# Six-layer transformer stack: first job's loads first, later set-up work, three PSUM banks for the last job's experts, new nominal times

### Which function is being tuned?

```python
x = _layernorm(x + _L0_attn_ref(x, ...))             # 16 heads of 8, causal, shaped; values are x itself
x = _layernorm(x + _L0_xattn_ref(x, ctx, ctx, ...))  # 16 heads of 8, keys and values from ctx
x = _layernorm(x + _L0_ffn_ref(x, ...))              # ternary weights, 8-bit rows, depthwise conv of 3 taps, silu
x = _layernorm(x + _L1_attn_ref(x, ...))             # one head of 128, rotary
x = _layernorm(x + _L1_xattn_ref(x, ctx, ctx, ...))  # 16 heads of 8
x = _layernorm(x + _L1_ffn_ref(x, ...))              # one head of 128, then 8 experts:
# in the last layer, after its attention x = x + a:
gates = softmax(x @ Wg + bg)                                  # 8 gates
hmid = relu(einsum('bsh,ehd->bsed', x, W1) + b1)              # 8 experts, 128 -> 512
eout = einsum('bsed,edh->bseh', hmid, W2) + b2                # 512 -> 128
return x + einsum('bse,bseh->bsh', gates, eout)
```

### Which lines change?

1. Loads. The SyncE queue issues job 0's five loads ahead of the 960 KB of later weights, which were first before; ScalarE's queue issues the first five weight matrices ahead of the constants. Loads of `xT` and `cT` have a semaphore of their own, and the first projection waits for these and no longer for the other three loads.
2. Set-up. The ternary weights, the conv taps and the experts' weights are worked out at later nominal times (`prepare`).
3. The last job's experts. `up` goes round three banks (`pZ` and stream 0's `pS` and `pT`), and `down` alternates between `pY` and stream 0's `pG` from expert to expert.
4. Nominal times. `WHEN`, `START`, `EXPERTS_AFTER` and `UNIT` have new values, partly one for each job. The distance from job to job stays 74.05.

```diff
-LOADS = 5
+LOADS = 3
-LEAD = 20.0
-CYCLE = 148.1
-OFFSET = 74.05
-STRETCH = 1.35
+START = [21.2, 95.25, 169.3, 243.35, 317.4, 391.45, 465.5, 539.55]
+STRETCH = [1.35] * JOBS
+EXPERTS_AFTER = [1.5, 1.3, -1.0, 1.1, 1.5, 1.4, 1.2, 12.9]
+UNIT = [1.43, 1.44, 1.44, 1.44, 1.43, 1.43, 1.44, 0.41]
+SETUP = 1.473
-EXPERTS_AFTER = 1.5
-UNIT = 1.43
-TURN = GATES + (UNITS + LAG) * UNIT + 7.0
-WHEN = {"keys": 0.0, "values": -18.6, "spread0": 4.6, "mha0": 6.5, "k2": 17.8, "ln0": 20.1, "x1": 22.0,
-        "spread1": 24.7, "mha1": 27.4, "o1": 40.3, "y1": 41.3, "ln1": 41.3, "quantise": 44.1, "xq": 46.2,
-        "conv": 51.6, "ln2": 57.0, "x3": 64.7, "rope": 64.0, "sha0": 67.3, "ln3": 72.7, "x4": 75.1,
-        "spread2": 77.1, "mha2": 78.6, "o2": 92.4, "y2": 93.3, "ln4": 94.6, "x5": 96.2, "sha1": 98.5,
-        "x6": 105.9, "end": 108.0}
+WHEN = {"keys": 0.0, "values": -4.1, "spread0": 4.9, "mha0": 6.5, "k2": 19.1, "ln0": 20.1, "x1": 23.3,
+        "spread1": 26.5, "mha1": 27.6, "o1": 40.6, "y1": 42.2, "ln1": 42.4, "quantise": 44.0, "xq": 46.2,
+        "conv": 51.4, "ln2": 62.5, "x3": 64.7, "rope": 64.0, "sha0": 67.1, "ln3": 71.9, "x4": 74.5, "spread2": 77.2,
+        "mha2": 78.5, "o2": 92.0, "y2": 93.2, "ln4": 94.0, "x5": 96.6, "sha1": 98.5, "x6": 106.1, "end": 108.0}
...
+def prepare(t):
+    return 20.0 + (t - 20.0) * SETUP
...
 def setup_sync(nc, sp, k, ins):
-    yield 0.5
+    yield 2.0
     sp.dma_start(k.wp[:, EARLY * P:], ins["wp"][:, EARLY * P:]).then_inc(k.w_rest_in, 16)
-    yield 13.0
+    yield 7.0
     sp.dma_start(w1, ins["w1c"]).then_inc(k.ternary_in, 16)
...
-    yield 15.0
+    yield 8.0
     for tap in range(2):
...
-    yield 45.0
+    yield prepare(65.0)
...
-        yield 50.0 + 4.0 * piece
+        yield prepare(70.0 + 6.0 * piece)
...
 def setup_scalar(nc, act, k, ins):
     yield 0.0
+    act.dma_start(k.wp[:, 0:EARLY * P], ins["wp"][:, 0:EARLY * P]).then_inc(k.w_in, 16)
     act.dma_start(k.consts[:], ins["consts"]).then_inc(k.consts_in, 16)
-    act.dma_start(k.wp[:, 0:EARLY * P], ins["wp"][:, 0:EARLY * P]).then_inc(k.w_in, 16)
...
 def setup_vector(nc, dve, k):
-    yield 20.0
+    yield prepare(40.0)
     dve.wait_ge(k.ternary_in, 32)
...
-    yield 25.0
+    yield prepare(44.0)
...
-    yield 35.0
+    yield prepare(55.0)
     dve.wait_ge(k.conv_in, 16 * 4)
...
 def job_sync(nc, sp, k, J, ins):
-        sp.dma_start(toks(k.xT[:], s), ins["xT"][:, lo:lo + ST]).then_inc(k.loaded[s], 16)
-        sp.dma_start(toks(k.cT[:], s), ins["cT"][:, lo:lo + ST]).then_inc(k.loaded[s], 16)
+        sp.dma_start(toks(k.xT[:], s), ins["xT"][:, lo:lo + ST]).then_inc(k.loaded_T[s], 16)
+        sp.dma_start(toks(k.cT[:], s), ins["cT"][:, lo:lo + ST]).then_inc(k.loaded_T[s], 16)
...
 def job_tensor(nc, pe, k, J):
     yield J.at("keys")
-    pe.wait_ge(k.loaded[s], 16 * LOADS * J.times(1, 1))
+    pe.wait_ge(k.loaded_T[s], 32 * J.times(1, 1))
...
     project("k0", k.xT, S_[:, 0:ST])
+    pe.wait_ge(k.loaded[s], 16 * LOADS * J.times(1, 1))
+    if J.n == 0:
+        pe.wait_ge(k.consts_in, 16)
...
+def tail(J):
+    return J.n == JOBS - 1
+
+def up_banks(J):
+    return 3 if tail(J) else 1
+
+def up_bank(k, J, n):
+    return (k.pZ[:, 0:ST], bank_s(k, 0)[:, 0:ST], bank_t(k, 0)[:, 0:ST])[n % up_banks(J)]
+
+def down_bank(k, J, e=0):
+    return bank_g(k, 0)[:, 0:ST] if tail(J) and e % 2 else k.pY[:, 0:ST]
...
 def experts_tensor(nc, pe, k, J):
-        else:
-            pe.wait_ge(k.up_read, first)
-        bank = up_bank(k)
+        if n >= up_banks(J):
+            pe.wait_ge(k.up_read, first - up_banks(J) + 1)
+        bank = up_bank(k, J, n)
...
-        if j == 0 and e:
-            pe.wait_ge(k.y_scaled, EXPERTS * J.n + e)
+        if j == 0 and e > tail(J):
+            pe.wait_ge(k.y_scaled, EXPERTS * J.n + e - tail(J))
...
     yield J.then(0.2)
+    if tail(J):
+        pe.wait_ge(k.lo_done[0], J.split("x6"))
     pe.wait_ge(k.lo_done[s], J.split("x6"))
```

More of the change, by code:

```diff
@@ L87, in __init__, with then @@
         self.n, self.s, self.c = n, n % 2, n // 2
-        self.start = LEAD + self.c * CYCLE + self.s * OFFSET
-        self.experts = self.at("end") + EXPERTS_AFTER
+        self.start = START[n]
+        self.experts = self.at("end") + EXPERTS_AFTER[n]
         if before is not None:
-            self.experts = max(self.experts, before.experts + TURN)
+            self.experts = max(self.experts, before.then(GATES + 7.0, UNITS + LAG))
     def at(self, place, after=0.0):
-        return self.start + STRETCH * (WHEN[place] + after)
-    def then(self, after):
-        return self.experts + after
+        return self.start + STRETCH[self.n] * (WHEN[place] + after)
+    def then(self, after, units=0):
+        return self.experts + after + units * UNIT[self.n]
     def filled(self, name):
@@ L318, in allocate @@
     k.loaded = sems("loaded")
+    k.loaded_T = sems("loaded_T")
     k.base_a = sems("base_a")
@@ L510, in setup_sync @@
     sp.dma_start(k.stage[:, 1], ins["conv"][2 * HIDDEN:3 * HIDDEN].partition_broadcast(P)).then_inc(k.conv_in, 16)
-    yield 15.5
+    yield 14.0
     sp.wait_ge(k.set_act, 4)
     sp.dma_start(k.stage[0:1, 2], ins["convb"]).then_inc(k.conv_in, 16)
-    yield 45.0
+    yield prepare(65.0)
     sp.wait_ge(k.tap_lo, 3)
@@ L534, in setup_tensor @@
     yield 0.0
-    pe.wait_ge(k.consts_in, 16)
     pe.wait_ge(k.w_in, 16)
-    yield 22.0
+    yield prepare(41.5)
     pe.wait_ge(k.set_pool, 1)
@@ L550, in setup_scalar @@
     act.dma_start(k.stage[:, 2:4].rearrange("p a b -> p (a b)"), ins["spread_q"]).then_inc(k.spread_in, 16)
-    yield 3.0
+    yield 11.0
     act.wait_ge(k.small_in, 32)
@@ L556, in setup_scalar @@
     nc.scalar.copy(k.blockb[:], k.const("block")).then_inc(k.set_act, 1)
-    yield 4.0
+    yield 12.0
     act.wait_ge(k.spread_in, 16)
@@ L561, in setup_scalar @@
     for tap in range(3):
-        yield 29.0 + 3.0 * tap
+        yield prepare(48.0 + 3.0 * tap)
         act.wait_ge(k.tap, tap + 1)
         nc.scalar.copy(k.w1c[:, tap, 0, :], k.tap_out[tap]).then_inc(k.tap_hi, 1)
-    yield 48.0
+    yield prepare(68.0)
     act.wait_ge(k.moe_in, 16 * 3)
@@ L570, in setup_scalar @@
     for piece in range(PIECES):
-        yield 56.0 + 4.0 * piece
+        yield prepare(76.0 + 6.0 * piece)
         src, hi, _ = piece_views(k, piece)
@@ L594, in setup_gpsimd @@
     taps = [conv[:, 0:HIDDEN], conv[:, HIDDEN:2 * HIDDEN], k.stage[:, 1]]
-    yield 27.0
+    yield prepare(46.0)
     pool.wait_ge(k.w1_ternary, 1)
@@ L600, in setup_gpsimd @@
     for tap in range(3):
-        yield 32.0 + 3.0 * tap
+        yield prepare(51.0 + 3.0 * tap)
         pool.wait_ge(k.tap_hi, tap + 1)
@@ L605, in setup_gpsimd @@
     for piece in range(PIECES):
-        yield 57.0 + 4.0 * piece
+        yield prepare(77.0 + 6.0 * piece)
         src, hi, lo = piece_views(k, piece)
@@ L627, in setup_vector @@
     V.tensor_reduce(k.ws[:, 1:2], w2, AX_X, ALU.add, apply_absolute_value=True).then_inc(k.w_abs, 1)
-    yield 23.0
+    yield prepare(42.0)
     dve.wait_ge(k.w_pe, 1)
@@ L640, in setup_vector @@
     V.tensor_scalar(w1, w1, MAGIC, -1.0, ALU.subtract, ALU.max).then_inc(k.w_abs, 1)
-    yield 26.0
+    yield prepare(45.0)
     dve.wait_ge(k.w_abs, 7)
@@ L658, in setup_vector @@
     V.tensor_tensor(k.convb[32:33, :], cb, k.convb[0:1, :], ALU.subtract).then_inc(k.w_abs, 1)
-    yield 49.0
+    yield prepare(69.0)
     dve.wait_ge(k.set_act, 5)
@@ L697, in job_sync @@
     else:
-        yield J.at("sha1", 3.0) - CYCLE
+        yield Job(J.n - 2).at("sha1", 3.0)
         sp.wait_ge(k.s_v[s], J.times(8, 0))
@@ L1082, in job_scalar @@
     yield J.at("keys", 0.5)
-    if J.c == 0:
-        act.wait_ge(k.loaded[s], 16 * LOADS)
     act.wait_ge(k.bank_filled[s], J.filled("mc"))
@@ L1088, in job_scalar @@
     act.wait_ge(k.bank_filled[s], J.filled("p0"))
+    if J.n == 0:
+        act.wait_ge(k.small_in, 32)
     hi("k1")
@@ L1092, in job_scalar @@
     if J.c == 0:
+        act.wait_ge(k.loaded[s], 16 * LOADS)
         act.wait_ge(k.set_pool, 11)
@@ L1509, in unit, with up_at @@
     return n // (EB + 1), n % (EB + 1)
-def up_at(J, n):
-    return J.then(GATES + n * UNIT)
+def up_at(J, n, after=0.0):
+    return J.then(GATES + after, n)
 def is_block(n):
     return 0 <= n < UNITS and n % (EB + 1) < EB
[L1521 to L1531, removed]
+def tail(J):
[6 more added lines that the diff above has]
+    return bank_g(k, 0)[:, 0:ST] if tail(J) and e % 2 else k.pY[:, 0:ST]
 def experts_tensor(nc, pe, k, J):
@@ L1565, in down @@
             pe.wait_ge(k.acc_init, J.n + 1)
-        if j == 0 and e:
-            pe.wait_ge(k.y_scaled, EXPERTS * J.n + e)
+        if j == 0 and e > tail(J):
+            pe.wait_ge(k.y_scaled, EXPERTS * J.n + e - tail(J))
         cols = slice((EB * e + j) * P, (EB * e + j + 1) * P)
-        nc.tensor.matmul(down_bank(k), k.w2e[:, cols], k.hh[:, e % 2, j, :], start=(j == 0), stop=(j == EB - 1)
```

(39 more changed lines are left out.)

### Where does the old version spend its time?

The page is one execution under the profiler, slowest core; times in us unless marked ns, Lnnn a source line. Parts: engine busy times, 40 slices in busy tenths (PEclk is TensorE's granted clock), DMA queues, the critical chain, the costliest instruction groups (busy, mean ns, idle before and its releaser), DMA issues.

```text
span 769.3 us, 14434 instructions
## 1 busy us (share of the span) xinstructions
PE 629.9 (82%) x5234; PEld 417.7 (54%) x5234; DVE 529.2 (69%) x1429; ACT 401.0 (52%) x906; POOL 141.4 (18%) x193
## 2 busy tenths in 40 slices
PE   2545576678999899999998999899989998888685
PEld 2223244445666566657665767576656664555342
DVE  4744576848787888787878787878788777453201
ACT  2324233526665656565665566556656564454242
POOL 6312201010202120211211122112120212111111
PEclk9655678869999999999999999999999999999698
DMA  9234010011001200020003000300030000000000
GB/s 262 69 106 141 29 26 29 1 35 56 29 2 35 62 19 12 16 82 2 29 1 96 2 29 1 96 1 29 3 89 9 29 2 7 1 1 1 8 0 8
DMA packets 35945, 28.01 MB, mean 36 GB/s; under 512 B 3801, under 2 KB 32481, under 8 KB 35874
## 3 DMA queue, kind: packets, MB, share of 16 engines
q1 hardware_dynamic: 35154, 25.65, 11.2%
q10 hardware_dynamic: 720, 1.44, 0.6%
HBM read 19.73 MB, written 7.34 MB: 35 GB/s over the span
## 4 chain that ended last, share of the span: by engine, by line
PE 56%; DVE 19%; ACT 12%; issue 5%; POOL 5%; DMA 1%; SPq 0%; POOLq 0%; ACTq 0%; DVEq 0%
PE pY L1569 12%; PE pS L727 7%; PE pT L802 6%; PE pT L727 5%; PE pG L817 4%; PE pZ L1539 4%; PE pS L791 3%; ACT hh L1625 3%; DVE x L1290 3%; PE pZ L1541 3%; PE pZ L1540 3%; PE pG L727 2%; POOL rstd L1478 2%; DVE pt L1222 2%; PE pG L765 2%
## 5 line engine op out<-in xcount | busy, mean ns | idle before, releaser
L1569 PE MATMUL pY<-hh,w2e 128*128 128x256 f32 x512 | 162.9, 401 | 0.0
L1625 ACT ACTIVATE hh<-pZ,cols 128x256 f32<-128x256 f32 x256 | 121.4, 474 | 75.9 <-PE pZ L1541 75.6
L1720 POOL TENSOR_TENSOR acc<-acc,ym 128x256 f32<-128x256 f32 x64 | 47.2, 737 | 314.9 <-DVE ym L1683 314.9
L1036 ACT CAST pt<-pT 128x512 f16<-128x512 f32 x96 | 56.1, 585 | 64.1 <-PE pT L802 64.1
L1539 PE MATMUL pZ<-x6h,w1e 128*128 128x256 f16 x256 | 72.1, 282 | 19.0 <-ACT hh L1625 15.7
L1569 PEld LDWEIGHTS pY<-hh,w2e 128*128 128x128 f32 x512 | 79.0, 193 | 11.7 <-issue 3.8
L1207 DVE TENSOR_REDUCE mx<-pS 128x8 f32<-128x512 f32 x96 | 66.0, 688 | 24.4 <-PE pS L791 24.1
L1222 DVE TENSOR_TENSOR pt<-pT,pt 128x512 f16<-128x512 f32 x96 | 65.5, 683 | 18.5 <-ACT pt L1036 18.0
L817 PE MATMUL pG<-vb,pt 128*64 128x36 f16 x768 | 54.8, 192 | 20.8 <-DVE pt L1222 13.1
L1541 PE MATMUL pZ<-x6h,w1e 128*128 128x256 f16 x256 | 70.9, 277 | 0.0
L1540 PE MATMUL pZ<-x6h,w1e 128*128 128x256 f16 x256 | 70.8, 277 | 0.0
(11 more groups left out here) (204 smaller groups left out, 1183.2 us busy)
## 6 DMA issues: line engine op xcount, KB each, us to landing
k_scratch<-kh SPq DMA_DIRECT2D x48, 128.0 KB, 1.8
ks<-k_scratch SPq DMA_DIRECT2D x96, 64.0 KB, 2.0
sx<-in_x SPq DMA_DIRECT2D x16, 128.0 KB, 3.0
stage<-in_w1e SPq DMA_DIRECT2D x8, 256.0 KB, 3.5
w2e<-in_w2e SPq DMA_DIRECT2D x8, 256.0 KB, 4.5
xT<-in_xT SPq DMA_DIRECT2D x8, 128.0 KB, 2.3
cT<-in_cT SPq DMA_DIRECT2D x8, 128.0 KB, 2.5
x<-in_x SPq DMA_DIRECT2D x8, 128.0 KB, 2.6
```

Of the source, the lines that this page charges most:

```text
L1569: nc.tensor.matmul(down_bank(k), k.w2e[:, cols], k.hh[:, e % 2, j, :], start=(j == 0), stop=(j == EB - 1)).then_inc(k.down_b, 1)
L1625: nc.scalar.activation(k.hh[:, e % 2, j, :], up_bank(k), ACT.Relu, bias=k.cols[:, B1COL + b:B1COL + b + 1]).then_inc(k.up_read, 1)
```

### What were the times without the change?

| | |
|---|---|
| median of 3 runs | 771.83 us |
| profiled execution, its own time | 771.1 us |
| its span in the trace | 769.3 us |
| mean granted TensorE clock | 0.918 |
| busy share PE, VectorE, ScalarE, GpSimd | 82%, 69%, 52%, 18% |

### Faster or slower?

The kernel now needs 2.6% less time.

The kernel after takes 754.82 us (median of four runs, 750.58 to 755.46) against 772.49 us (771.61 to 775.64), 17.7 us less. The ratio on record is 0.974 with a 95% interval of 0.9714 to 0.9766; the quotient of the two medians is 0.977, a little above that interval, so differences of one or two us between ratios carry nothing here. The forecast was 752 us, range 744 to 761. The profiled execution took 755.0 us, with a span of 753.2 us and a mean granted TensorE clock of 0.904.

What follows compares the result with a forecast made beforehand. The prediction took TensorE to bound the middle of the span, leaving gains at the two ends: 771.8 - 14 (last experts) - 4 (loads) - 2 (set-up) = about 752 us, range 744 to 761.

Steps and rivals of the forecast that it cites:

- Middle of the span: Between the two ends: TensorE bounds, busy 74.37 of 80 us; new nominal times counted as nothing, only widening the range.
- Last experts: Job 7's experts alone at the end: three up banks take the relu out of the loop, 14 us less.
- Loads: At the start: first projection at about 8 instead of 13.78 us, part lost again to delayed key transfers, 4 us gained.
- this loss: At the start: transfers that now follow delay the keys' write and re-read, leaving 4 us of the earlier projection's gain.
- Later set-up: At the start: VectorE's ternary set-up, in the chain from 21.79 us ahead of the first scores, moves behind; 2 us gained.
- The sum: Whole kernel: 771.8 less 14, 4 and 2 us gives about 752 us; faster by over 0.5% at 0.93.

### Why was the prediction right in its total, and where it failed?

The main cause of the 17.7 us is the end of the span: job 7's experts run alone there, and with one bank for the up projections the relu's 0.47 us stood in a loop with three matmuls. The kernel before with the bank rings and nothing else took 759.74 us against 773.77 us, 14.0 us less. The total came out close partly by luck, as two misses of the prediction nearly cancelled (last point).

Two names are used below. "First scores" are the first attention scores of job 0; "job n's sum" is the start of the VectorE instruction that reads a job's finished sum at the end of its experts.

- **Middle of the span: "what can be won lies at the two ends", nominal times counted as nothing.** This missed about 3 us. The surest number is that of the five full cycles from job 0's sum to job 5's: 395.6 to 395.8 us in each of three traces with the old nominal times, 392.4 to 392.9 in each of five with the new ones. With the old times put back, the whole kernel took 758.94 us against 754.82, 4.1 us more; the ratios to the kernel before, 0.981 and 0.974, say 5 us, and their intervals leave 1.5 to 9. TensorE's busy 363 to 364 us of 392 in the stretch from 250 to 642 us, at a granted clock of 1.00 and 0.99, left room for this. Which pieces of the new order bring it was not tried.
- **Last experts: blocks 0.77 us apart, 3.2 us an expert, 14 us less.** The mechanism and the saving were right. Measured were 0.76 us a block and 3.45 us an expert; the gate's unit costs 0.41 us on TensorE, not 0.15, as the down matmul behind it also takes 0.2 us longer in the chain. Per expert that is 1.58 us less than the 5.03 of before, 12.6 us for eight. From the first `up` matmul to the last expert's product the eight took 29.9 us (44.1 before), where the prediction had 26 to 28 after and 41 before: both some 3 us short, and their difference right. The prediction's rows were of blocks at the higher clock, but the first expert ran for the most part at the level of 1.2 GHz (granted clock 0.50): its product came 6.4 us after the first `up` matmul, against 3.45 us for each later expert (before, 10.1 against 5.03). Before, its four blocks started 1.39 us apart, and the clock rose only at about 728 us. After, TensorE had matmuls without a gap, and the clock rose at about 721; from job 6's sum to the first product 3.7 us of the 14.2 were won. What let the clock rise earlier is not shown, as no run changed it alone. TensorE is now busy 30.38 of 32 us in the experts, so the relu is out of the loop. With a single bank for the down projections and the three for up, the stretch took 39.5 instead of 38.5 us: the up ring carries it. The Trainium skill's page "PSUM — Partial Sum Buffer", section "Summary: rules for kernel authors", says to target a different bank where PSUM is read while matmuls run; these traces agree, with 1.07 us a block before and 0.76 after.
- **Loads: the first projection at about 8 us, 4 us of it kept.** This is the step that failed. The first projection did come early, at 6.35 instead of 13.78 us, but nothing was kept: the first scores moved by 0.46 us. The lead was lost in two places. The matmuls behind the first projection waited until 11.82 us for job 0's other loads, so that of 7.4 us only 3.0 reached the write of the keys (13.93 us; 16.91 with the old load order put back). And the first scores wait for that write and its re-read. 2.9 MB of set-up transfers had been issued on the same queue up to 12.4 us (960 KB of weights, 640 KB for job 1, 1.3 MB of ternary weights and conv taps), and some 1.5 MB of what both queues had been given was still to move (an estimate: 5.0 MB less the 253 GB/s of the first 13.93 us). The write took 5.5 us to land in the median, and 1.8 us both in the kernel before and with the set-up transfers moved behind it; SyncE waited 4.1 us for it before the re-read, against 0.4 before. The prediction named this loss and sized it wrongly. With the old load order put back, the first scores came at 24.52 us, no later than with the new one (25.23 us), and the ratio was 0.9719 (0.9696 to 0.9743), no worse than 0.974. With the set-up transfers moved behind the keys' traffic instead, the first scores came at 19.80 us and the kernel took 746.58 us, 0.9641. The Trainium skill's page "DMA: Bandwidth & Descriptors", section "Queues, rings and completion order", says "On each SDMA engine descriptors are consumed in ring order", though a later one may finish its write before an earlier one. The 5.5 against 1.8 us for the same write on the same queue agrees; whether the order in the queue or the shared bandwidth cost the 3.7 us no run separates.
- **Later set-up: 2 us.** Not shown in the time. With the set-up work back at its old places the ratio was 0.9759 (0.9732 to 0.9787) against 0.974: 1.5 us, within the noise. At the start it is worth more. The old places put VectorE's ternary sums, and so a wait for a transfer, ahead of the last step before the keys' write (13.48 to 19.59 us), and on ScalarE the casts of the conv taps ahead of that of the queries: the first scores came at 28.61 us instead of 25.23. The prediction looked at VectorE's work from 21.79 us on; in the kernel before the sums of the same set-up already stood ahead of the keys (18.38 us), and the keys' write moved from 19.41 us to 16.91 with the later set-up and the old load order. By job 0's sum 1.0 us of that was left.
- **The sum.** 14 for the last experts, 4 for the loads, 2 for the set-up and 0 for the nominal times was forecast; about 14 from the rings, 3 to 5 from the nominal times and about 0 from loads and set-up together were found. The last follows also from two runs: the rings alone have 0.9817, and rings, loads and set-up with the old nominal times 0.981. A gain of 3 to 5 us that was not counted and 6 us counted that did not come nearly cancelled, which is luck; that is why 752 us was close to 754.8.

### What carries over to other kernels?

Where a stage runs alone at the end, write down its loop: if another engine's latency stands between two uses of one bank, a ring of banks pays, and what is left is the first engine's own work (here 0.76 us a block). An earlier first instruction is worth nothing by itself: follow the chain to the next transfer that it needs, and count the bytes already queued ahead of that transfer, for a small write that all wait for should be issued ahead of bulk loads that nobody needs yet. In a kernel with in-order streams, a busy share of 93% in the middle does not mean that a new order of the pieces gives nothing.

### What did the runs show of the hardware?

Executions with the same instructions up to job 7's experts differ by 3 to 4 us, and most of that is there by 250 us. The kernel before and the one with the bank rings alone are such a pair: first scores at 25.69 and 25.58 us, job 0's sum at 248.3 and 252.0 us. The kernel after and the one with a single down bank are another: 25.23 and 24.83 us, then 249.8 and 246.6 us. TensorE's granted clock differs in between. The stretch from 120 to 150 us of the kernel before, of its pair, of the kernel after and of its pair:

```profile
120.00:150.00 30.00, 18.87 (x218) 12.13 (x218) 24.07 (x58) 13.14 (x27) 2.83 (x4) 0.85 0.06 18
120.00:150.00 30.00, 20.61 (x209) 13.44 (x207) 22.32 (x51) 12.65 (x25) 2.84 (x4) 0.78 0.06 19
120.00:150.00 30.00, 22.74 (x198) 14.14 (x198) 22.95 (x47) 12.98 (x27) 6.27 (x7) 0.60 0.27 88
120.00:150.00 30.00, 20.19 (x205) 13.63 (x205) 23.21 (x50) 14.18 (x29) 5.45 (x6) 0.75 0.28 88
```

In each pair the execution with the lower clock from 120 to 150 us (0.78 against 0.85, 0.60 against 0.75) is the one whose job 0 ends later. From 150 to 180 us it is so as well (0.62 against 0.70, 0.66 against 0.68), but from 90 to 120 us the second pair has it the other way (0.89 in the kernel after, 0.83 in its pair). From 30 to 60 us, where TensorE is busy little more than half the time, the clock is at its lower level of 1.2 GHz (0.50) in all of them; from 180 to 250 us it is at 2.4 GHz (1.00). So a lead of 2.9 us that the kernel after has over the kernel before at job 0's conv (83.38 against 86.24 us) is a lag of 1.5 us at job 0's sum, in two executions whose clock from 120 to 150 us is 0.60 and 0.85. That the clock is the reason is argued from these pairs, not shown by a run that changed it alone. The mean clock of a whole execution does not settle it: with the set-up work back at its old places, three executions took 755.37, 755.18 and 754.42 us at 0.956, 0.953 and 0.906.
